# Dividing DVE's steps at each dependence, with one multiply moved to GpSimd and the pattern products grouped, in a four-layer transformer kernel

**Trace summary.** The page is one execution under the profiler, slowest core; times in us unless marked ns, Lnnn a source line. Parts: engine busy times, 40 slices in busy tenths (PEclk is TensorE's granted clock), DMA queues, the critical chain, the costliest instruction groups (busy, mean ns, idle before and its releaser), DMA issues.

```text
span 1770.7 us, 83583 instructions
## 1 busy us (share of the span) xinstructions
PE 1674.2 (95%) x35621; PEld 1413.4 (80%) x35621; DVE 1554.2 (88%) x3984; ACT 1470.1 (83%) x3587; POOL 805.1 (45%) x1721
## 2 busy tenths in 40 slices
PE   5987899999999999999999999999999999999998
PEld 4766778888878888888888888878888878877887
DVE  6887889989989999889989998989999998999865
ACT  3675789888988988898898988889898887777896
POOL 5333434545454444444444444435444544444342
PEclk9999999999999999999999999999999999999999
DMA  7000000001000000000000000000000000000000
GB/s 230 3 16 8 18 24 18 15 18 30 18 24 24 9 24 18 24 24 24 19 13 19 24 24 24 24 3 24 24 24 24 24 15 18 18 15 15 3 6 16
DMA packets 57823, 41.81 MB, mean 24 GB/s; under 512 B 13553, under 2 KB 56177, under 8 KB 57329
## 3 DMA queue, kind: packets, MB, share of 16 engines
q1 hardware_dynamic: 57456, 36.46, 7.1%
HBM read 31.99 MB, written 4.46 MB: 21 GB/s over the span
## 4 chain that ended last, share of the span: by engine, by line
PE 61%; DVE 23%; ACT 7%; issue 4%; POOL 2%; DMA 2%; SPq 1%; DVEq 0%; POOLq 0%
PE half L1028 8%; PE half L904 7%; PE half L930 7%; DVE top L1178 6%; PE half L945 6%; PE half L973 5%; PE half L963 4%; PE half L1037 4%; PE half L777 3%; PE half L891 3%; PE half L956 3%; PE half L880 3%; PE half L876 3%; DVE q_heads L1170 2%; PE half L926 2%
## 5 line engine op out<-in xcount | busy, mean ns | idle before, releaser
L1178 DVE TENSOR_REDUCE top<-half 128x32 f32<-128x2048 f32 x160 | 364.5, 2279 | 30.4 <-PE half L904 29.2
L1347 ACT ACTIVATE pT<-half 128x512 f32<-128x512 f32 x640 | 329.9, 604 | 59.4 <-PE half L930 57.5
L723 POOL TENSOR_TENSOR shifted<-moments,eps 128x2 f32<-128x2 f32 x256 | 50.4, 197 | 424.1 <-DVE moments L1144 421.7
L930 PE MATMUL half<-q_heads,k_heads 32*128 32x128 f32 x5120 | 232.2, 297 | 1.8 <-issue 1.8
L1382 ACT ACTIVATE pT<-half,mod 128x64 f32<-128x64 f32 x896 | 196.7, 338 | 22.1 <-PE half L1028 20.8
L930 PEld LDWEIGHTS half<-q_heads,k_heads 32*128 32x128 f32 x5120 | 201.4, 186 | 3.6 <-issue 2.2
L904 PE MATMUL half<-k_heads,q_heads 32*128 32x128 f32 x5120 | 190.1, 283 | 10.9 <-issue 5.2
L745 POOL TENSOR_TENSOR top<-top 128x32 f32<-128x32 f32 x160 | 39.9, 249 | 349.4 <-DVE top L1178 349.3
L725 POOL TENSOR_TENSOR rstd<-shifted,minus_halves 128x2 f32<-128x2 f32 x256 | 183.8, 718 | 20.1
L904 PEld LDWEIGHTS half<-k_heads,q_heads 32*128 32x128 f32 x5120 | 161.1, 187 | 37.8 <-issue 18.7
L945 PE MATMUL half<-pT,v_cols 128*32 128x64 f32 x10240 | 177.6, 220 | 13.4 <-issue 8.3
(11 more groups left out here) (154 smaller groups left out, 4018.2 us busy)
## 6 DMA issues: line engine op xcount, KB each, us to landing
gates<-gate_store SPq DMA_DIRECT2D x128, 128.0 KB, 3.1
x_rows<-x SPq DMA_DIRECT2D x32, 128.0 KB, 2.9
c_rows<-context SPq DMA_DIRECT2D x32, 128.0 KB, 2.2
out<-n_rows SPq DMA_DIRECT2D x32, 128.0 KB, 1.9
w_sb<-weights SPq DMA_DIRECT2D x1, 1856.0 KB, 7.2
w_sb<-weights SPq DMA_DIRECT2D x2, 512.0 KB, 6.0
logit_bias<-logit_store SPq DMA_DIRECT2D x64, 1.5 KB, 3.5
row_sb<-rows SPq DMA_DIRECT2D x1, 769.5 KB, 7.9
```

The costliest lines, as they stand in the source:

```text
L930: mm = nc.tensor.matmul(halves[HALF_OF[n]][:, g, tb * D:(tb + 1) * D], k_heads[s][part, tb, :, :], q_heads[s][part, tb, :, :], start=False ...
L1178: nc.vector.tensor_reduce(term[s][0], halves[HALF_OF[n]][:, :, :].rearrange("p g (c k) -> p g c k", k=SEQ), AX.X, ALU.max).then_inc(tops_r ...
L1347: nc.scalar.activation(turn_cols[s][:, g, :], halves[HALF_OF[n]][:, g, :], ACT.Exp, scale=ATT_SCALE).then_inc(scores_read, 1)
```

**Old kernel.**

| | us |
|---|---|
| median of 3 runs | 1776.84 (1774.59 to 1777.32) |
| the profiled execution, its own time | 1773.16 |
| its span in the trace | 1770.7 |
| TensorE matmul busy | 1674.2 (95%), 35621 instructions |
| TensorE weight load busy | 1413.4 (80%) |
| DVE busy | 1554.2 (88%), 3984 instructions |
| ScalarE busy | 1470.1 (83%), 3587 instructions |
| GpSimd busy | 805.1 (45%), 1721 instructions |
| chain that ended last | PE 61%, DVE 23%, ACT 7%, issue 4%, POOL 2%, DMA 2% |

**Reference program.**

```python
def attend(q, k, v):                        # 16 heads of 8 channels
    p = softmax(q @ k.T * 8 ** -0.5)
    return p @ v
# layer 0, from cond: sh_sa, sc_sa, g_sa, sh_ff, sc_ff, g_ff
x = x + g_sa * proj(attend(*qkv(ln(x) * (1 + sc_sa) + sh_sa)))
x = x + proj(attend(q(ln(x)), *kv(context)))
x = x + g_ff * fc2(gelu(fc1(ln(x) * (1 + sc_ff) + sh_ff)))
# layer 1: cross attention, both sides normed and modulated from cond
x = x + proj(attend(q(mod_q(ln(x))), *kv(mod_kv(ln(context)))))
# layer 2: as layer 0, with ln(context) in its cross attention
...
# layer 3: one head over the context, then three routed experts and a gate
nx = ln(x) * gamma + beta
ev = softmax(nx @ Wq @ (context @ Wk).T * 128 ** -0.5) @ (context @ Wv)
comb = concat([nx, ev, cond])
pr = softmax(comb @ router_W + router_b)
routed = sum_e((silu(comb @ e_w1[e] + e_b1[e]) @ e_w2[e] + e_b2[e]) * pr[e])
g = sigmoid(silu(comb @ gate_w1 + gate_b1) @ gate_w2 + gate_b2)
out = x + g * (routed @ out_w + out_b)
```

**Modification.**

1. Each step in which DVE waited for its own result is divided there into steps of the table of their own: moments after stats, shift after cols, add after out or fc2, inverse, weigh and back after values, and nine in layer 3 and the context's part. `SEQUENCE` is a new table with the longer list of steps, and `HALVES` (which PSUM half a tops or scores takes) differs in one entry. DVE's later part waits on a recorded count instead of on the count just made.
2. The multiply of the values by the inverse sums is done by GpSimd, in the step weigh, between two semaphores of each stream.
3. In scores, all sixteen pattern products are issued first, and then the sixteen key products; before, four of one and four of the other took turns.
4. The counters of emptied banks follow the order in which the divided steps free them.

```diff
-    return [("q", a), ..., ("values", None), ("out", a)]
+            ("values", None), ("inverse", None), ("weigh", None), ("back", None), ("out", a)] + gated(a)
...
 # GpSimd
+                    if kind == "weigh":
+                        count.next(sums_inverted[s])
+                        nc.gpsimd.tensor_tensor(o_rows[s][:, :].rearrange("p (n a d) -> p n a d", a=2, d=HD),
+                                                by_query[s][:, :, 0:2 * HD].rearrange("p n (a d) -> p n a d", a=2),
+                                                inv_sum[s][:, :, :].unsqueeze(3).broadcast_to([D, GROUP * 4, 2, HD]),
+                                                ALU.mult).then_inc(o_weighed[s], 1)
...
 # TensorE, scores
                         for tb in range(GROUP):
                             for g in range(TURNS):
                                 part = slice(32 * g, 32 * g + 32)
                                 nc.tensor.matmul(halves[HALF_OF[n]][:, g, tb * D:(tb + 1) * D], of_keys[part, 2 * tb:2 * tb + 2, :], low[s][part, :],
-                                                 start=True, stop=False)
+                                                 start=tb == 0, stop=False)
+                        for tb in range(GROUP):
                             for g in range(TURNS):
                                 part = slice(32 * g, 32 * g + 32)
                                 mm = nc.tensor.matmul(halves[HALF_OF[n]][:, g, tb * D:(tb + 1) * D], k_heads[s][part, tb, :, :], q_heads[s][part, tb, :, :],
-                                                      start=False, stop=True)
+                                                      start=False, stop=tb == GROUP - 1)
...
 # DVE
-                def own_result(ins):
+                def makes(what, s, ins):
+                    nonlocal owned
+                    owned += 1
                     ins.then_inc(own, 1)
-                    count.next(own)
+                    made[what, s] = own, owned
+
+                def after(what, s):
+                    dve.wait_ge(*made[what, s])
...
-                        src = banks.take()
-                        own_result(nc.vector.tensor_tensor(bank4(src), bank4(src), over_tokens(mod[s][:, arg[0], :]), ALU.mult))
-                        nc.vector.tensor_tensor(nT[s][:, :, :], bank4(src), over_tokens(mod[s][:, arg[1], :]), ALU.add).then_inc(v_emptied, 1)
+                        held[s] = banks.take()
+                        makes("scaled", s, nc.vector.tensor_tensor(bank4(held[s]), bank4(held[s]), over_tokens(mod[s][:, arg[0], :]), ALU.mult))
+
+                    if kind == "shift":
+                        after("scaled", s)
+                        nc.vector.tensor_tensor(nT[s][:, :, :], bank4(held[s]), over_tokens(mod[s][:, arg[1], :]), ALU.add).then_inc(v_emptied, 1)
...
                         nc.vector.transpose(weighed[s], banks.take()[:, :]).then_inc(v_emptied, 1)
-                        dve.wait_ge(v_emptied, banks.uses)
-                        by_query = weighed[s].rearrange("p (n c) -> p n c", c=4 * HD)
-                        own_result(nc.vector.reciprocal(inv_sum[s][:, :, :], by_query[:, :, 2 * HD:WIDE]))
-                        own_result(nc.vector.tensor_tensor(o_rows[s][:, :].rearrange("p (n a d) -> p n a d", a=2, d=HD),
-                                                           by_query[:, :, 0:2 * HD].rearrange("p n (a d) -> p n a d", a=2),
-                                                           inv_sum[s][:, :, :].unsqueeze(3).broadcast_to([D, GROUP * 4, 2, HD]), ALU.mult))
-                        nc.vector.transpose(oT[s][:, :, :].rearrange("p g q -> p (g q)"), o_rows[s][:, :]).then_inc(o_turned, 1)
+                        made["by_query", s] = v_emptied, freed_by(n, FOR_VECTOR)
+
+                    if kind == "inverse":
+                        after("by_query", s)
+                        nc.vector.reciprocal(inv_sum[s][:, :, :], by_query[s][:, :, 2 * HD:WIDE]).then_inc(sums_inverted[s], 1)
+
+                    if kind == "back":
+                        count.next(o_weighed[s])
+                        nc.vector.transpose(oT[s][:, :, :].rearrange("p g q -> p (g q)"), o_rows[s][:, :]).then_inc(o_turned[s], 1)
```

More of the change, by code:

```diff
@@ L139, in attention, with gated, moments, columns @@
     return [("q", a), ("k", a), ("v", a), ("tops", None), ("lows", None), ("scores", None),
-            ("values", None), ("out", a)]
+            ("values", None), ("inverse", None), ("weigh", None), ("back", None), ("out", a)] + gated(a)
+def gated(layer):
+    return [("add", None)] if layer["gate"] is not None else []
 def mlp(m):
-    return [("fc1", (m, 0)), ("fc1", (m, 1)), ("fc2", m)]
+    return [("fc1", (m, 0)), ("fc1", (m, 1)), ("fc2", m)] + gated(m)
 def cross(eps, how, a, kv=None):
-    stats, normal, cols = norm(eps, how)
     query, keys, values, *rest = attention(a)
-    return [stats] + ([("kvnorm", kv)] if kv else []) + [keys, values, normal, cols, query] + rest
+    before = [("kvnorm", kv)] + ([("kvshift", kv)] if isinstance(kv[1], tuple) else []) if kv else []
+    return moments(eps) + before + [keys, values] + columns(how) + [query] + rest
+def moments(eps):
+    return [("stats", eps), ("moments", eps)]
+def columns(how):
+    return [("normal", None), ("cols", how)] + ([("shift", how)] if isinstance(how, tuple) else [])
 def norm(eps, how):
-    return [("stats", eps), ("normal", None), ("cols", how)]
+    return moments(eps) + columns(how)
 GROUP_STEPS = (
-    [("load", None), *norm(TIGHT, (M_L0 + 1, M_L0))[:-1], ("context", None), ("cols", (M_L0 + 1, M_L0))] + attention(SELF0)
+    [("load", None), *moments(TIGHT), ("normal", None), ("context", None), ("c_moments", None)]
+    + columns((M_L0 + 1, M_L0))[1:] + attention(SELF0)
     + cross(TIGHT, "plain", CROSS0)
@@ new lines @@
+    "233110f440231f110000443f000240f413333200f133010f2200020010413324020141032142101131031032110113221111"
+    "0101311000412031010300120010402220101320202351342132411001100132000002100240121300141011500442143000"
+    "2503120003301300200113212111201051020111220331021020203400201402020103340130002043013114123501314123"
+    "5145503212152552312221444423235424224152435311432031433315254145301023131253513551550351050032015024"
+    "2044312314414151121102454402135332130400452234330002435535205433320325254552013444521543045441205203"
@@ new lines @@
+    "1204234204202050245545055442520222052345104131125231501152011122350231443143042153415443432005104553"
+    "0500305551045433415053301255352111251203403133121531411352312423021054550324532233533315350303010055"
+    "0341540041424024545211410534143240451011541420024104013530040133130423252203011214004204214241224130"
+    "4124152430434241440234154412445535530200530354123520250020350520202012535045135514220433354203524551"
+    "5553134301133045421211253553520225001355551413521310124513423002150242043130305340433201114342150311"
@@ new lines @@
+    "1001424350322251234043521144021244424305513202010042041304520201043031035002340131514253001431115234"
+    "5530125525211231222144423234542422415234531313442103331525540134502155535321103113505100533205201422"
+    "4431301414415211211450402413335203104054223043003243553520433352035254255021234515404004302515442034"
+    "2024322214240545550405544250023524512041311222503125125103112250123114404343251143544400323005514033"
+    "5500555104454313051530235525113151023402313321543112323115432102540505023435301053533332152353105003"
@@ new lines @@
+    "4441504021402544214150344351124041511054120240401403130003135413025203223013142014040124124241422041"
+    "4215243403425144402411554424345533152000350342325050220035025020021350525415351424203353205325511503"
+    "1553333014452121253525543051422545530154315021131102451324302015022404310330435403323014114120035111"
+    "1042433055212235524403241104224144230341202010424001305420203100303041552003041313514125053142311145"
+    "5302112522553122214443224352442241524353311342403312510354402130130355002351531551531155321042445204"
@@ new lines @@
+    "2313114014512121104540213433523010405422300433024533255045333202355452250321445445104040435250123040"
+    "2234222452045554105045425023033545221112211042520251510112213502313144403425134415443230055001545303"
+    "0055510445431535031305525221213215031420313311154131513324220312540053043322303053313305555010353441"
+    "5404104022541545240341514312404151105441204021041033030015343103225200323114201402402421414124220411"
+    "5342345501244035245554444245414113000235054330022022033505222000153205415535142203443532052355111353"
@@ new lines @@
+    "5514033334054413212250545351055522250135211513410221514332200150404231300335403334201413142150313114"
+    "1002451022230243452514410552244412330120201044020413045202301334000010234501341512315003431152145503"
+    "2125255211322211434422435242244154235313341214033325410302141553352115530553155101053325124402034103"
```

(106 more changed lines are left out.)

115 lines of the change are left out of this document (49 added, 66 removed).

**After the run.** Faster: a run takes 1.6% less time than it did.

| | before | after |
|---|---|---|
| median, us | 1775.71 (4 runs, 1772.8 to 1777.32) | 1745.43 (4 runs, 1737.98 to 1746.08) |
| ratio | | 0.9836, 95% interval 0.9814 to 0.9859 |
| profiled execution, its span | 1773.16, 1770.7 | 1745.36, 1743.3 |

What follows compares the result with a forecast made beforehand. TensorE was taken as tightest and full, with 61% of the chain of waits and DVE 23%. Gains of 16 and 28 us less 15 for GpSimd gave about 29 us net: 1748 us, range 1718 to 1774.

Steps and rivals of the forecast that it cites:

- the grouped products: Scores: sixteen pattern products cost 0.25 us a block instead of 0.35, 16 us of TensorE's own time over 160 blocks, counted directly.
- DVE's relief: Moved multiply and divided steps make DVE about 70 us per 1000 lighter; its 23% of the chain makes this 28 us.
- the way through GpSimd: Values' longer way through GpSimd, 265 ns plus two handovers for 160 blocks, mostly hidden by five other streams; charged 15 us.
- the waits for its own results: DVE's gaps before dependent instructions, 34 ns each, filled by another stream's work; an estimated 25 us per 1000.
- feared case: Multiply queues behind GpSimd's other steps, DVE waits at transpose back, output projection stalls TensorE: 1812 us; slower given 0.12.

**Why the forecast time came true while its sum did not.**

The forecast was 1748 us from a sum of three terms (16 us for the grouped products, 28 for DVE's relief, 15 to be paid for the way through GpSimd, 29 net). The kernel went from 1775.7 to 1745.4 us, 30 us. The direction and the total hold, and TensorE and DVE were the engines that mattered. But each term was mis-sized, and that the errors cancelled to within 3 us was luck.

**The main cause is the multiply taken off DVE, about 20 us, which pays only in the new order of steps; the grouped products give about 12 us more.** With the multiply alone put back on DVE, in the new order, the kernel took 1764.4 us (ratio to the kernel before 0.9946, against 0.9836): the move is worth 19.5 us there, and DVE's share of the chain of waits is 10% with it and 21% without. With the grouping alone undone it took 1757.1 us (0.9901): that is worth 12 us. With both undone, so with only the divided steps and the new order, it took 1779.6 us (1.0022), 4 us more than the kernel before. From there the grouping alone brings 13.5 us and the move alone 21.5; both together bring 33, which less those 4 is the 29 us of the changed kernel (0.9836 of 1773). Each difference is known to some 5 us.

The new order (the steps divided, in the new table, with DVE's waits for its own results put off) brings nothing by itself, but the move needs it. A walk from the old kernel to the new one shows this, in which each stage differs from the one before by one part of the change (ratios to the kernel before, steps in us of its 1773):

| stage | ratio | step, us |
|---|---|---|
| products grouped | 0.9956 | -8 |
| multiply also on GpSimd, old order | 1.0255 | +53 |
| new table, DVE still waiting at once for its own results | 1.0022 | -41 |
| these waits put off to the step that needs them | 0.9836 | -33 |

With the waits alone put back in the changed kernel it took 1775.4 us: there, hiding them is worth 33 us. These 33 us are not to be added to the 19.5 and the 12, since they are measured in a table made for hidden waits.

**Grouping the products: saving too small, share passed on too large.** The step said that a round of four and four no longer exposes a float32 weight load behind a short bf16 product, which was estimated at 0.1 us for a block, and that TensorE is full, so all 16 us count directly. The block went from 1.33 to 1.16 us, so 0.17 us, 27 us in all. What reached the end was 8 us in the old kernel and 12 to 13.5 in the new order. That was the step that failed in kind: "busy 97%" did not mean that TensorE's saved time is the kernel's. TensorE's busy time fell by 18 us with the grouping alone and the profiled span by 12. The chain still ran 23% through DVE. Where the missing 13 to 19 us went was not isolated. That the short patterns hid no float32 load is a reading of the timeline, not tested by itself.

**DVE's relief: the price per microsecond held for the multiply, not for the waits.** The step charged DVE's share of the chain, 23%, for each microsecond taken off it. The multiply is 77 us, so 18 us. Left out of the old kernel altogether, with DVE's wait for it, it brought 15.6 us, and moved within the new one 19.5 to 21.5. For the waits for its own results I had 25 us per 1000 of idle time, which at 23% gives 10 us over the kernel. They were worth 33. The 34 ns of idle time before each dependent instruction was only part of it: with the waits put back in the new table DVE's busy time also rose, from 1420.7 to 1452.5 us, mostly since its records overlap by 188 us and no longer by 213. The 33 us hold for that table alone: the divided steps, the new table and the hidden waits together, with the multiply still on DVE and the products in turns, cost 4 us against the kernel before, where the forecast had them bring 10. The Trainium skill, page "VectorE: DVE Perf Modes", section "The DRAIN you can't avoid", says that a semaphore between chained DVE instructions costs nothing extra, by a test with copies of one form. Here the measurement decides against carrying that over: the same instructions with the waits back took 1775.4 us in place of 1745.4.

**What the sum left out: the order of the steps is a term of its own.** It was treated as free. DVE's busy time fell by 67 us through division and new table alone and the time rose by 4 us; it fell by 64 us through leaving out the multiply in the old order and the time fell by 16. Busy time was thus not the measure. From the traces, the median time from the start of DVE's first transpose of the values to the end of its transpose back, paired by stream (113 to 115 blocks between 300 and 1500 us), is 2.04 us in the old kernel and 1.57 without the multiply, but 3.44 us with the steps divided only. The output projection's wait for these values is 8.1 us in all in the old kernel, 1.8 without the multiply, and 26.0 with the steps divided only. That the longer way of each stream's values eats the division's gain fits these numbers, but was not tested alone. It can't be the whole account, as the changed kernel has nearly as long a way, 3.10 us, with a wait of 13.5 us, and is the faster one. How much of the 4 us is the table's and how much the hidden waits', with the multiply on DVE, stays open.

**GpSimd's price: 15 us charged, about 4 found, which these runs can't tell from nothing.** With the multiply left out on every engine, in the new table, the kernel took 1739.4 us (0.9813, interval 0.9778 to 0.9847), against 1745.4 (0.9836, 0.9814 to 0.9859). The duration was overstated too: 640 ns, not 748. The Trainium skill, "GPSIMD Engine Reference", section "3.1 Elementwise — side-by-side cycle accounting", has GpSimd 1.96 times as slow as DVE on a float32 addition of 2048 elements. In this case the 256-element multiply took 640 ns on GpSimd against a mean of 483 on DVE before, 1.3 times. DVE's median over the whole kernel was 426 ns, and by that it is 1.5 times.

**The feared case was real, in another kernel.** I gave a DVE that waits in order for a GpSimd busy with other steps as the way to 1812 us. In the changed kernel GpSimd does come late, in 43 of 160 blocks over 0.2 us after the inversion's end and up to 7.6 us, but DVE waits for it 26.5 us in all, in 42 blocks. With the old order of steps kept, DVE waited 162.6 us, in all 160 blocks, and the kernel took 1817.05 us. That this is near 1812 is in part luck: the bad case charged 0.5 us a block for a multiply that stands behind GpSimd's other steps, where the trace has about 0.27 (0.35 us on average from inversion to multiply, less the 0.08 of the median block), and most of the 1.02 us that DVE waited in each block is the multiply's own 0.63. The divided steps are what keeps the move from costing 53 us.

**What to carry to other kernels.**

Work can be moved off an engine that walks a fixed order only if the order also gives the other engine time to return it: the same move cost 53 us in the old order and saved 19.5 in the new one. Don't price an engine's saved time in full, even at 97% busy: of TensorE's 27 us a third to a half came through. Its share of the chain of waits is a better first guess, but no more than that. It was right for the multiply (23% of 77 us is 18, measured 16 to 21), too high for TensorE's saving (61% of 27 us is 16, measured 8 to 13.5), and wrong for the waits for own results (10 us by the share; 33 won or 4 lost, by what they were measured with). Take the order of steps as a term of its own, and test parts by undoing them in the final kernel as well as adding them to the old one, as the two answers differ.

**What the runs showed of the hardware that was not expected.**

- Sixteen bf16 pattern products of 32x128 weights, issued together on four row groups, put off the first float32 weight load behind them by 0.18 us. In turns with float32 products the same sixteen made the block 0.35 us longer than such float32 products alone (1.33 against 0.98 us).
- A DVE that waits at once for its own result loses more than the 34 ns of idle time shown before the next instruction: with the waits put back its busy time was also 32 us longer over the kernel, 24 us of it because its neighbouring instructions overlapped less.
- A 128x256 float32 multiply on GpSimd, with one operand read repeatedly over 8 channels, took 640 ns. Its other additions and multiplies of this size took 732 to 744 ns in the same stretch.
